# One block for projections and attention, and second products beside the first maximum blocks

**Profile.** How to read it: one execution, slowest core, us unless ns; L and a number is a source line. 1 busy time by engine, 2 the same in 40 slices (tenths; PEclk the granted TensorE clock), 3 DMA queues, 4 the chain that set the end, 5 groups by cost and what they waited for, 6 DMA issues and landing times. The chain is left out here.

```text
span 1744.0 us, 40262 instructions
## 1 busy us (share of the span) xinstructions
PE 1523.5 (87%) x14142; PEld 1001.2 (57%) x14144; DVE 1180.4 (68%) x2255; ACT 980.2 (56%) x2029; POOL 432.9 (25%) x681
## 2 busy tenths in 40 slices
PE   5979999999999999998789975999784499999990
PEld 4843333333333333335678864888673189999980
DVE  6767999999999999931478758544458922222225
ACT  2425888888888888882254421444222055555543
POOL 3125501010110101000013236322212045555540
PEclk9966999999999999998899986999897599999995
DMA  5942223233233323010100002333208632222218
GB/s 172 285 171 38 45 45 58 46 57 60 49 70 55 60 56 60 9 21 20 13 1 1 1 14 50 101 96 89 65 1 292 191 116 69 70 71 69 71 58 289
DMA packets 122966, 135.24 MB, mean 78 GB/s; under 512 B 29300, under 2 KB 93832, under 8 KB 122696
## 3 DMA queue, kind: packets, MB, share of 16 engines
q1 hardware_dynamic: 110056, 107.60, 24.4%
q0 software_dynamic: 7584, 20.72, 3.7%
q10 hardware_dynamic: 5184, 4.98, 0.8%
HBM read 92.23 MB, written 36.04 MB: 74 GB/s over the span
## 5 line engine op out<-in xcount | busy, mean ns | idle before, releaser
L1878 DVE TENSOR_REDUCE mx<-ps 128x1 f32<-128x1024 f32 x512 | 622.2, 1221 | 26.3 <-PE ps L2022 21.3
L1915 ACT ACTIVATE PR<-ps 128x512 f32<-128x512 f32 x1024 | 557.3, 599 | 96.6 <-PE ps L2067 38.3
L2022 PE MATMUL ps<-KQ 48*128 48x512 f32 x1024 | 392.5, 466 | 10.3 <-PEq L249 6.0
L2067 PE MATMUL ps<-KQ 50*128 50x512 f32 x1024 | 381.0, 452 | 0.0
L2051 PE MATMUL ps<-PR,VO 128*32 128x256 f32 x4096 | 331.5, 396 | 9.0 <-ACT PR L1915 8.5
L2067 PEld LDWEIGHTS ps<-KQ 50*128 50x128 f32 x1024 | 155.7, 187 | 218.2 <-ACT PR L1915 200.8
L2051 PEld LDWEIGHTS ps<-PR,VO 128*32 128x32 f32 x4096 | 81.0, 108 | 196.7 <-ACT PR L1915 98.7
L2022 PEld LDWEIGHTS ps<-KQ 48*128 48x128 f32 x1024 | 160.5, 194 | 29.3 <-DVE mx L1878 23.1
L1764 PEld LDWEIGHTS ps<-e_xinT,e_w 128*128 128x128 f32 x1264 | 155.0, 193 | 5.8 <-issue 1.8
L1764 PE MATMUL ps<-e_xinT,e_w 128*128 128x128 f32 x1264 | 155.7, 277 | 1.1 <-ACT e_xinT L1696 1.1
L1754 PE MATMUL ps<-eW,e_hiddenT 128*128 x632 | 149.3, 379 | 0.0
(11 more groups left out here) (273 smaller groups left out, 2089.5 us busy)
## 6 DMA issues: line engine op xcount, KB each, us to landing
qk_parts<-parts SPq DMA_DIRECT2D x8, 2048.0 KB, 8.5
TB<-toeplitz_lines SPq DMA_DIRECT2D x32, 512.0 KB, 6.4
KQ<-qk_parts SPq DMA_DIRECT2D x96, 128.0 KB, 4.7
KQ<-qk_parts SPq DMA_DIRECT2D x192, 64.0 KB, 2.4
eW<-in_L_ffn_W SPq DMA_DIRECT2D x16, 512.0 KB, 6.7
eW<-in_L_ffn_W SPq DMA_DIRECT2D x8, 1024.0 KB, 12.8
e_got<-expert_outputs SPq DMA_DIRECT2D x16, 512.0 KB, 10.1
X<-in_L_attn_x SPq DMA_DIRECT2D x8, 512.0 KB, 4.5
```

Of the source, the lines that this page charges most:

```text
L1878: nc.vector.tensor_reduce(mx[:, u % RING, h * QT + q:h * QT + q + 1], ps[:, b:b + 2].rearrange("p a n -> p (a n)"), AX, ALU.max, negate=Tr ...
L1915: nc.scalar.activation(PR[:, kt % 2, h], ps[:, st_bank(u, s)], ACT.Exp).then_inc(exp_done, 1)
L2022: made = nc.tensor.matmul(ps[:, max_bank(u, t) + k], of_tile(queries(u % RING), h, q), kq[half(h, KROWS), 0, h % HR, k * BANK:(k + 1) * BA ...
L2067: nc.tensor.matmul(ps[:, st_bank(u, s)], kq[half(h, AROWS), 0, h % HR, kt * P:(kt + 1) * P], queries(u % RING)[half(h, AROWS), qc, h % HR] ...
```

**Starting point.**

| | before |
|---|---|
| median of 3 runs | 1741.73 us (1737.44 to 1749.21) |
| profiled execution | 1745.76 us, span 1744.0 us |
| TensorE busy | 1523.5 us, 87% of the span |
| VectorE busy | 1180.4 us, 68% |
| ScalarE busy | 980.2 us, 56% |
| GpSimd busy | 432.9 us, 25% |
| reductions of the maximum blocks | 512, 622.2 us in all, 1221 ns each |
| exponentials | 1024, 557.3 us in all, 599 ns each |

**Computes.**

```python
x = x + attn(layernorm(x))        # (4, 1024, 256), 16 heads of 16
    q, k, v = x @ Wq, x @ Wk, x @ Wv
    q1, q2, k1, k2 = halves of q and k in each head
    w = softmax(quadrant_weights)
    k_eff1 = w[0] * k1 + w[1] * k2
    k_eff2 = w[2] * k1 + w[3] * k2
    attn = softmax((q1 @ k_eff1.T + q2 @ k_eff2.T) * 8 ** -0.5)
    out = (attn @ v) @ Wo
x = x + ffn(layernorm(x))         # ternary weights and a low-rank part
x = x + state_space(layernorm(x))
x = x + mixture_of_experts(layernorm(x))   # 16 experts, top 2
```

**Patch.** Projections and attention share one block, in which every engine goes on with its part of the attention when it has done its part of the projections. `attention` returns one function for each engine, and waits on semaphores (`projected`, `parts_stored`, `banks_free`) stand where the border was. The first two maximum blocks are computed among the last chunk's products for V, in banks 0 to 3. The other 26 of the first 28 follow once V is copied, and each of their matmuls has a second one behind it, on a head of the other row half, whose product goes to bank 4 or 6 and is used by nobody. VO is set by GpSimd and no longer by VectorE. At the start of the projections the order is another: the first chunk is normalised ahead of the mixing of Wk, turned and cast ahead of the cast of Wk, the products wait for the low part of one weight at a time, the first two chunks are unrolled on TensorE and GpSimd, and the rows of ones in KQ are set behind the third and the fourth root instead of ahead of the first products.

```diff
+                    HIGH_ORDER, LOW_ORDER = (Wq, Wv, Wk), (Wq, Wk, Wv)
...
+                    def projected(eng):
+                        eng.wait_ge(v_done, NC)
+
+                    def parts_stored(eng, h):
+                        eng.wait_ge(stored[h], 16 * (NC // 2 + 1))
+
+                    def banks_free(eng, n):
+                        if n < 3 * DK:
+                            eng.wait_ge(lo_ready, 2 * DK * NC + n)
+                        else:
+                            eng.wait_ge(v_kept, NC + 1)
+                    att = attention(nc, sem, s2, sbuf, ps, KQ, queries, kq_loaded, load_qk, V, slot, sums, maxima, packed, heads_moved, weighed,
+                                    invert_sums, spread_inverses, weigh_heads, ffw, projected, parts_stored, banks_free)
                     with nc.Block() as block:
...
+                                    sp.wait_ge(ones_set, 4)
...
-                            for h in range(2):
-                                sp.wait_ge(stored[h], 16 * (NC // 2 + 1))
+                            att.sync(sp)
...
+                            pool.sem_inc(lo_ready, 2 * DK)
                             norm.start(pool)
-                            for c in range(2):
-                                norm.root(pool, c, c)
-
-                            pool.wait_ge(norm.rooted, 2)
-                            for r in range(2):
+                            norm.root(pool, 0, 0)
+                            norm.root(pool, 1, 1)
+
+                            def set_ones(r):
+                                pool.wait_ge(norm.rooted, r + 3)
                                 for y in range(2):
                                     nc.gpsimd.memset(KQ[r][HALF * y + 32:HALF * (y + 1), 0].rearrange("p h n -> p (h n)").bitcast(F32), 1.0).then_inc(ones_set, 1)
                                 pool.wait_ge(ones_set, 2 * r + 2)
-                            pool.sem_inc(lo_ready, 2 * DK)
 
                             def body(c, h):
                                 if more(c, 2):
                                     norm.root(pool, c + 2, h)
-                            chunks(pool, body)
+                                if isinstance(c, int) and c < 2:
+                                    set_ones(c)
+                            chunks(pool, body, first=True)
+                            att.gpsimd(pool)
...
+                            norm.apply(dve, 0, 0, lambda k: xn[:, 0, k])
...
-                            stats(1, 1)
-                            norm.apply(dve, 0, 0, lambda k: xn[:, 0, k])
-                            dve.wait_ge(k_mixed, 2 * DK)
-
-                            def low_weights(n, dst):
-                                dve.wait_ge(w_hi, n + 1)
-                                nc.vector.tensor_tensor(dst[1], W[:, n], dst[0].bitcast(F32), op=ALU.subtract).then_inc(w_lo, 1)
-                            for n in (Wq, Wk, Wv):
-                                low_weights(n, [w[:, n] for w in wsplit])
+
+                            def low_weights(n):
+                                dve.wait_ge(w_hi, HIGH_ORDER.index(n) + 1)
+                                nc.vector.tensor_tensor(wsplit[1][:, n], W[:, n], wsplit[0][:, n].bitcast(F32), op=ALU.subtract).then_inc(w_lo, 1)
 
                             def low(c, h):
                                 dve.wait_ge(xh_ready, c + 1)
                                 nc.vector.tensor_tensor(xT[1][:, h].rearrange("p k n -> p (k n)"), ps[:, 0:2].rearrange("p a n -> p (a n)"),
                                                         xT[0][:, h].rearrange("p k n -> p (k n)").bitcast(F32), op=ALU.subtract).then_inc(xl_ready, 1)
+                            low_weights(Wq)
                             low(0, 0)
+                            dve.wait_ge(k_mixed, 2 * DK)
+                            low_weights(Wk)
+                            low_weights(Wv)
+                            stats(1, 1)
...
+                            att.vector(dve)
...
-                            for n in (Wq, Wk, Wv):
+                            for n in HIGH_ORDER:
+                                if n == Wk:
+                                    high(0, 0)
+                                    act.wait_ge(k_mixed, 2 * DK)
                                 act.wait_ge(w_loaded[n], 16)
-                                if n == Wk:
-                                    act.wait_ge(k_mixed, 2 * DK)
                                 nc.scalar.copy(wsplit[0][:, n], W[:, n]).then_inc(w_hi, 1)
-                            high(0, 0)
...
+                            att.scalar(act)
...
-                            pe.wait_ge(w_lo, 3)
...
+                                    if is_first(c) and m % DK == 0:
+                                        pe.wait_ge(w_lo, LOW_ORDER.index(m // DK) + 1)
...
+                                if is_first(c):
+                                    pe.wait_ge(w_lo, LOW_ORDER.index(Wv) + 1)
                                 for k in range(CT):
+                                    if not more(c, 1) and k % 2 == 0:
+                                        att.first_maximum(pe, k // 2)
...
-                            chunks(pe, body)
...
+                            chunks(pe, body, first=True)
+                            att.tensor(pe)
...
-            nc.vector.memset(VO[:], 1.0).then_inc(ready, 1)
...
-            for t in range(AHEAD + LEAD):
-                for k in range(QC):
-                    first_pass(t // MAXES, t % MAXES, k)
...
+        ffw.magnitudes(nc, act, kept)
+        for h in range(2):
+            parts_stored(act, h)
...
+    def gpsimd(pool):
+        projected(pool)
+        nc.gpsimd.memset(VO[:], 1.0).then_inc(vo_set, 1)
+        pool.wait_ge(vo_set, 1)
+        parts_stored(pool, 0)
+        for y in range(2):
+            nc.gpsimd.memset(KQ[RING - 1][HALF * y + 32:HALF * (y + 1), 0].rearrange("p h n -> p (h n)").bitcast(F32), 1.0).then_inc(ones_ready, 1)
+        pool.wait_ge(ones_ready, 2)
...
+        projected(sp)
+        ffw.load(sp)
+        for h in range(2):
+            parts_stored(sp, h)
+        rows(0, 0)
...
+    def first_maximum(pe, t):
+        if t > 0:
+            banks_free(pe, 2 * t)
+        for k in range(QC):
+            first_pass(pe, 0, t, k)
+
+    def tensor(pe):
+        def beside(t, k):
+
+
+            h, q = order[t]
+            other = (h + HR) % HG
+            nc.tensor.matmul(ps[:, ST_BANK + other // HR * (SLOTS - 1)], of_tile(queries(0), other, q), KQ[0][half(other, KROWS), 0, other % HR, k * BANK:(k + 1) * BANK], start=True, stop=True)
...
+        banks_free(pe, 2 * PAIRS + SLOTS)
+        for t in range(PAIRS, AHEAD + LEAD):
+            for k in range(QC):
+                first_pass(pe, t // MAXES, t % MAXES, k)
+                beside(t % MAXES, k)
```

More of the change, by code:

```diff
@@ L1 @@
+from collections import namedtuple
 from contextlib import ExitStack
@@ L118 @@
 more = lambda c, k: not isinstance(c, int) or c + k < NC
+EnginePrograms = namedtuple("EnginePrograms", "vector scalar gpsimd sync tensor first_maximum")
 class Count:
@@ L248, in transformer_kernel @@
                     stored = [sem(f"parts_stored{h}") for h in range(2)]
+                maxima = AttentionMaxima(sbuf, st)
+                sums = sbuf(st, "sums", [P, SEQ])
+                ffw.load_buffers(sbuf, st, sem)
+                ffw.inputs = fastb_in, by_k(wfc_in), by_k(wproj_in), by_k(u_in), v_in, gate_in, by_k(wo_in)
+                with ExitStack() as s2:
+                    def projected(eng):
[9 more added lines that the diff above has]
+                                    invert_sums, spread_inverses, weigh_heads, ffw, projected, parts_stored, banks_free)
                     with nc.Block() as block:
@@ L444, with __init__ @@
 RANK = 16
+class AttentionMaxima:
+    def __init__(self, sbuf, stack):
+        QH = QT // QC
+        self.mx = sbuf(stack, "mx", [P, RING, HG * QT])
+        self.nmp = sbuf(stack, "nmp", [P, QC, 2, PARTS, HR * QH])
+        self.nmT = sbuf(stack, "nmT", [P, QC, P // 4])
 class FeedForwardWeights:
@@ L1867, in attention @@
     of_tile = lambda kq, h, q: kq[half(h, KROWS), q // QH, h % HR, q % QH * P:(q % QH + 1) * P]
-    with nc.Block() as block:
-        @block.vector
-        def _(dve):
-            nc.vector.memset(VO[:], 1.0).then_inc(ready, 1)
[L1874 to L1926, removed]
-                nc.gpsimd.memset(KQ[RING - 1][HALF * y + 32:HALF * (y + 1), 0].rearrange("p h n -> p (h n)").bitcast(F32), 1.0).then_inc(ones_ready, 1)
-            pool.wait_ge(ones_ready, 2)
-            pool.wait_ge(ready, 1)
-            def negated_rows(u, qc):
-                found = mx[:, u % RING].rearrange("p (y x b q) -> p y x b q", y=2, b=QC, q=QH)[:, :, :, qc]
-                hi, lo = (nmp[:, qc, :, a].rearrange("p y (x q) -> p y x q", q=QH) for a in range(PARTS))
-                n = QC * u + qc + 1
-                pool.wait_ge(red_done, MAXES * u + AHEAD * (qc + 1))
```

(308 more changed lines are left out.)

13 lines of the change are left out of this document (5 added, 8 removed).

**Forecast.** It took the start to wait for GpSimd, the border for a barrier and memset, and later score blocks to be bound by TensorE's low clock. 6 - 1 + 8 + 7.8 = 21 us gave 1721 us, range 1712 to 1734.

**Outcome.** The edit hardly moved the run time (-0.43%).

The changed kernel takes 1733.4 us (median of 20 runs, 1726.97 to 1745.94) against 1742.36 us for the kernel before (20 runs, 1735.45 to 1753.55). The ratio over all runs is 0.9957, with a 95% interval of 0.9938 to 0.9975: 9 us faster by the medians, where 21 were forecast. The profiled execution took 1730.33 us, span 1728.6 us.

A forecast was written before the change was run, and what follows sets the result against it.

The forecast's parts named there:

- the closed gap: Between projections and attention: removing TensorE's idle gap, with the second products, should hold the clock, minus 7.8 us.
- weak step: Score blocks, 143.6 to 163.1 us: sparse TensorE keeps its clock, given about 0.65; stretch takes 11.7 us, minus 7.8.
- their cost: In the 28 maximum blocks: VectorE sets the pace even at clock 0.50, so the added products cost nothing.
- rival: Clock falls, stays low longer, first stage collides: few us left, or 1745 us; within 1% 0.31, slower 0.03.
- The start: Start of the projections: first products begin near 16.5 us instead of 23.28, minus 6 us.
- the memsets: First chunks of the projections: KQ memsets now fall there and can slow VectorE, which may cost 1 us.
- The border: Projections to attention: maximum blocks among the last values' products, third reduction near 100.5 instead of 108.3, minus 8 us.

**Why the prediction was wrong, and where it was right.**

The direction was right and the size was not. 1721 us was forecast with a chance of 0.66 for faster by over 1%; the kernel took 1733.4 us against 1742.36, 0.43% less by the ratio over all runs. That lies inside the range of 1712 to 1734 only by its edge.

**The main cause** of the small gain is the clock of TensorE. The forecast took it that the second products and the closed gap would keep the clock at 1.00 through the first 28 maximum blocks, at a chance of 0.65, and save 7.8 us. That step failed. The granted clock fell to 0.50 at 98.4 us, inside those blocks, and the score blocks from 126 to 156.4 us ran at half clock: 19.12 us of reductions in 30.4 us. With four more products in each of those blocks, so that TensorE had the load of the score blocks, the clock stayed at 1.00, VectorE did 29.84 us of reductions in the same stretch, and the kernel took 1719.89 us, 14.2 us less than the changed kernel beside it (1734.13). That is as much as was missing (12.4 us), and in the attention alone it is 12.3 us between two profiles.

**Why the second products failed.** They lie on the other row half and run at the same time as the first ones: at full clock the two pairs of a block run for 0.73 us, while VectorE takes 1.22 us for its reduction; in the score blocks the weighting with V fills the rest. Taking the second products out left clock and pace as they were (19.08 us of reductions in the same 30.4 us). The forecast named this as its weak step: whether so sparse a TensorE keeps the clock. The Trainium skill, TensorE: Matmul & The Clock Gate, What's actually happening, puts the rule as "the default state is throttled, and activity releases the throttle"; the trace agrees, for the fuller load held 1.00 where the thin one did not.

**They also cost time.** The changed kernel took 1734.13 us, and beside it without the second products 1726.51 us; in another group of runs it took 1725.68 us without them. The forecast had put their cost at nothing. In the maximum blocks beside which they stand that holds: VectorE did 26.46 us of reductions in 27.3 us with them and 26.39 without. Where the 8 us go is open, and together with the 11 us that the clock took in the attention they are more than the 12.4 us missing, so the two are not cleanly separated. One pair of profiles differs by 12.7 us in span, only 3.4 of it up to the last reduction, and the rest lies in later stages, whose time also differs by 10 us between two executions of one and the same kernel.

**An earlier start of the score blocks does not mean an earlier rise of the clock.** The forecast had as its rival a clock that falls and then stays low for longer than before, but no price for one that falls and stays low as long as before. The low clock lasted 58 us (98.4 to 156.4), in the kernel before 61 us (102.6 to 163.7). But the score blocks, where it costs, began 13.8 us earlier and the clock rose only 7.3 us earlier, so 30.7 us of them ran at half clock instead of 24.1. That gives back 3 us in the profiled pair. Three more profiles of the changed kernel, one with and two without second products, have 58, 58 and 55 us of low clock; the kernel before with the new start alone has 85. What sets the end of the low clock stays open.

**The start** was right: 6 us less 1 for the memsets were forecast. The first products moved from 23.28 to 16.32 us, and 6.5 us of that were left at the last chunk although normalisations beside a memset took 2.96 us instead of 1.38. The new start alone made the kernel 7 us faster (1737.03 against 1744.03 us).

**The border** was right as well: 8 us were forecast for computing the first maximum blocks among the last products and dropping the barrier, and 7.0 were measured from the last chunk to the third reduction. Together they brought the first score block from 139.57 to 125.74 us.

**What to carry to other kernels.**

Where a stage is bound by VectorE and TensorE idles in it, look at what the clock will be in the stage behind: here TensorE at 0.50 cost under 1 us in the maximum blocks (26.46 us of reductions in 27.3, against 27.18 at full clock) and 11 us in the score blocks after them. The filler products that held the clock were those that made the load of a stretch seen to hold it, in the same forms and spacing. Twice as many matmuls did not, and full-row products that kept TensorE listed as busy all the time did not either. And where the clock rises at another moment in each execution, judge by medians of runs: one profile of the kernel with the new start alone, 7 us faster by the medians, showed the attention ending 2 us later.

**What was not expected of the hardware.**

- With a product of 128 rows and 512 columns behind each matmul of the maximum blocks, in the kernel before, TensorE was listed as busy without a gap from 108 to 181 us, and the granted clock stayed at 0.50:

```profile
108.00:181.00 73.00, 73.00 (x102) 28.89 (x101) 30.73 (x26) 6.44 (x20) 15.96 (x28) 0.50 0.15 33
```

  A full busy share is no sign that the clock will rise. At the load of the score blocks it rose, but only after 24.1 us in the kernel before, 30.7 in the changed one and 45.9 with the new start alone; in this execution, where the score blocks begin at 181.8 us, it rose after 13, at about 195.
- Matmuls that alternate between 128 rows and 48 rows started 0.43 us apart at full clock and 0.72 at half. Without the change of form, matmuls of the same 512 columns start 0.24 us apart with 128 rows and 0.33 with 48, both at full clock.
- The state-space stage of the changed kernel took 10 us more in one execution than in another (174.7 against 164.9 us from the first to the last load of one tile), with a mean clock of 0.87 against 0.91 in its first half.
